# Row maxima carried to the operand rows within SBUF by SyncE, and one batch's expert results summed by 0/1 matmuls

## The diff under test

Row maxima: SyncE sends each parity's 24 rows of mT straight to the operand rows of qop, and the scratch tensor in DRAM is gone. ScalarE's next copy to the same mT waits for that transfer. Batch 3's experts: TensorE first puts x of the batch into the accumulator pvb by an identity matmul (hold_x). VectorE builds, for each expert, a 0/1 matrix of slots by tokens (take) and scales the expert's rows in one operation; TensorE multiplies the two into pvb (rejoin), and VectorE copies the sum to x. No rows of batch 3 go to token_rows.

```diff
+            def max_rows(L, s):                      # SyncE
+                b, g = divmod(s, NG)
+                sp.wait_ge(m_copied, L * STEPS + s + 1)
+                for par in range(2):
+                    row = par * HALF + MAX_ROW
+                    sp.dma_start(qop[row:row + 3, b % 2, 2 * g:2 * g + 2,:].rearrange("p j (i q) -> p (j i) q", i=NI),
+                                 mT[24 * par:24 * (par + 1), s % 2,:]).then_inc(m_in[g], 16)
...
-            def max_turn(L, s):                      # GpSimd
-                pool.wait_ge(m_copied, gs + 1)
-                pool.dma_start(scr_m[b, g], mT[:, s % 2,:]).then_inc(m_out[g], 16)
-            def max_rows(L, s):
-                pool.wait_ge(m_out[g], 16 * (L * B + b + 1))
-                src = scr_m[b, g].rearrange("(r part k) q -> r part k q", r=2, part=3)
-                for par in range(2):
-                    row = par * HALF + MAX_ROW
-                    pool.dma_start(qop[row:row + 3, b % 2, 2 * g:2 * g + 2,:].rearrange("p j (i q) -> p (j i) q", i=NI),
-                                   src[par]).then_inc(m_in[g], 16)
...
-                    act.wait_ge(m_out[gp % NG], 16 * (gp // NG + 1))
+                    act.wait_ge(m_in[gp % NG], 32 * (gp // NG + 1))
...
+            def hold_x():                            # TensorE
+                pe.wait_ge(x_done, RESIDUAL[1, 0, LAST] + 1)
+                pe.wait_ge(pv_copied, LAYERS * STEPS)
+                mm(pvb[:], ident[:], x[:, LAST * NI:,:].rearrange("p i c -> p (i c)"), start=True, stop=False)
+
+            def rejoin(e):
+                n = SENT * NE + e
+                pe.wait_ge(takes_ready, e + 1)
+                pe.wait_ge(y_ready, y_ops(n + 1))
+                for i in range(NI):
+                    last = mm(pvb[:, i * C:(i + 1) * C], takes[:, e, i * P:(i + 1) * P], y_rows[n % Y_BUFFERS][:, 0:C],
+                              start=False, stop=(e == NE - 1 and i == NI - 1))
+                last.then_inc(rejoined, 1)
...
+                if g == SENT:                        # VectorE, expert_turn
+                    V.scalar_tensor_tensor(out=y_rows[n % Y_BUFFERS][:, 0:C], in0=u[0:CAPACITY, 0, 0:C],
+                                           scalar=slot_w[:, e, LAST:LAST + 1], in1=gates[0:CAPACITY, B + LAST, 1,:],
+                                           op0=ALU.mult, op1=ALU.mult).then_inc(y_ready, 1)
+                    return
...
+            def take(e):
+                v.wait_ge(last_slots, 2)
+                V.tensor_scalar(takes[:, e,:], iota_t, home_f[:, e:e + 1], None, ALU.is_equal).then_inc(takes_ready, 1)
+
             def finish(b):
+                if b == LAST:
+                    v.wait_ge(rejoined, NE)
+                    v.wait_ge(x_done, RESIDUAL[1, 1, b])
+                    V.tensor_copy(xb.rearrange("p i c -> p (i c)"), pvb[:]).then_inc(x_done, 1)
+                    return
...
+    def kept(e):                                     # the order of stages
+        return [("expert_turn", SENT, e), ("take", e)]
...
+            out += [("dispatch", LAST, 0), ("dispatch", LAST, 1), ("hold_x",), ("slot_weights", LAST), ("last_tokens",)]
...
+    for e in range(NE + 2):
+        out += (hidden(SENT * NE + e + 1) if e + 1 < NE else []) + (outputs(SENT * NE + e) if e < NE else []) + \
+            (kept(e - 1) if 0 < e <= NE else []) + ([("rejoin", e - 2)] if e > 1 else [])
+        if e == NE:
+            out += [("bring", g) for g in range(SENT)] + [stage for b in range(LAST) for stage in (("finish", b), ("store", b))]
+    out += [("finish", LAST), ("store", LAST)]
```

More of the change, by code:

```diff
@@ L58 @@
 Y_BUFFERS = 4
+SENT = len(GROUPS) - 1
+LAST = B - 1
 REST = NE - 1
@@ L231, in build @@
         token_rows = nc.dram_tensor("token_rows", (2 * B * T, C), F32, kind="Internal").ap()
-        scr_m = nc.dram_tensor("scr_m", (B, NG, 48, P), BF16, kind="Internal").ap()
         ld_x = [sem(f"ld_x{b}") for b in range(B)]
@@ L254, in build @@
         reduced, msplit, m_copied = sem("reduced"), sem("msplit"), sem("m_copied")
-        m_out, m_in = [sem(f"m_out{g}") for g in range(NG)], [sem(f"m_in{g}") for g in range(NG)]
+        m_in = [sem(f"m_in{g}") for g in range(NG)]
         weights, pv_done, pv_copied = sem("weights"), sem("pv_done"), sem("pv_copied")
@@ L270, in build @@
         hidden1, yT_ready, y_ready = sem("hidden1"), sem("yT_ready"), sem("y_ready")
+        last_slots, takes_ready, rejoined = sem("last_slots"), sem("takes_ready"), sem("rejoined")
         homed = [sem(f"homed{k}") for k in range(Y_BUFFERS)]
@@ L292, in homes, with y_ops @@
             return sum(16 * len(GROUPS[m // NE]) for m in range(n % Y_BUFFERS, n + 1, Y_BUFFERS))
+        def y_ops(n):
+            return 2 * min(n, SENT * NE) + max(n - SENT * NE, 0)
         starts = {name: sum(n for _, n, _ in PACKS["rest"][:k]) for k, (name, _, _) in enumerate(PACKS["rest"])}
@@ L312, in weights_of @@
             return both[:, 0:FC[0] * P], both[:, FC[0] * P:2 * FC[0] * P].rearrange("p (k n) -> p k n", k=FC[0])
+        takes = pw[0:CAPACITY, 0:NE,:]
+        iota_t = pw[0:CAPACITY, NE,:]
         y_rows = [t[0:CAPACITY, k,:] for t in (full, rot) for k in range(2)]
@@ L468, in bring @@
             def bring(g):
+                assert g < SENT
                 for n in range(g * NE + NE - Y_BUFFERS, (g + 1) * NE):
@@ L479, in store @@
                 sp.dma_start(ov[b], x[:, b * NI:(b + 1) * NI,:]).then_inc(stored, 16)
-            work = dict(split_part=split_part, operands=operands, load_rest=load_rest, load_moe=load_moe,
+            work = dict(max_rows=max_rows, split_part=split_part, operands=operands, load_rest=load_rest, load_moe=load_moe,
                         rest_table_rows=rest_table_rows, blank_rows=blank_rows,
@@ L562, in expert_home @@
                 pool.wait_ge(slot_w_ready, GROUPS[g][-1] + 1)
-                pool.wait_ge(y_ready, 2 * (n + 1))
+                pool.wait_ge(y_ready, y_ops(n + 1))
                 for nth, b in enumerate(GROUPS[g]):
@@ L581, in lat @@
                 nc.gpsimd.tensor_tensor(lrstd[:], lve[:], negh[:], ALU.pow).then_inc(lat_rstd, 1)
-            def max_turn(L, s):
-                b, g = divmod(s, NG)
-                gs = L * STEPS + s
-                pool.wait_ge(m_copied, gs + 1)
-                pool.dma_start(scr_m[b, g], mT[:, s % 2,:]).then_inc(m_out[g], 16)
-            def max_rows(L, s):
-                b, g = divmod(s, NG)
-                pool.wait_ge(m_out[g], 16 * (L * B + b + 1))
-                src = scr_m[b, g].rearrange("(r part k) q -> r part k q", r=2, part=3)
-                for par in range(2):
-                    row = par * HALF + MAX_ROW
-                    pool.dma_start(qop[row:row + 3, b % 2, 2 * g:2 * g + 2,:].rearrange("p j (i q) -> p (j i) q", i=NI),
-                                   src[par]).then_inc(m_in[g], 16)
             def split_part(L, b, n, k):
@@ L611, in split_part @@
                         .then_inc(split[n], 1)
-            work = dict(far_rows=far_rows, clear=clear, stat=stat, lat=lat, max_turn=max_turn, split_part=split_part,
-                        max_rows=max_rows, scatter0=scatter0, gather0=gather0, scatter=scatter,
+            work = dict(far_rows=far_rows, clear=clear, stat=stat, lat=lat, split_part=split_part,
+                        scatter0=scatter0, gather0=gather0, scatter=scatter,
                         expert_home=expert_home)
@@ L1121, in expert_turn @@
                 n = g * NE + e
-                u = next_pair(y_ready, 2 * n + 1)
+                u = next_pair(y_ready, y_ops(n) + 1)
                 pe.wait_ge(yT_ready, n + 1)
@@ L1133, in _ @@
                         dispatch0=dispatch0, hidden0=hidden0_of, outputs0=outputs0, tokens=tokens, dispatch=dispatch,
-                        expert_hidden=expert_hidden, expert_out=expert_out, expert_turn=expert_turn)
+                        expert_hidden=expert_hidden, expert_out=expert_out, expert_turn=expert_turn, hold_x=hold_x, rejoin=rejoin)
             for name, *at in ORDER:
@@ L1545, in expert_turn @@
                 if n >= Y_BUFFERS:
-                    v.wait_ge(homed[n % Y_BUFFERS], homes(n - Y_BUFFERS))
+                    before_it = n - Y_BUFFERS
+                    if before_it < SENT * NE:
+                        v.wait_ge(homed[n % Y_BUFFERS], homes(before_it))
+                    else:
+                        v.wait_ge(rejoined, before_it - SENT * NE + 1)
+                if g == SENT:
[3 more added lines that the diff above has]
+                    return
                 bs = slice(GROUPS[g][0], GROUPS[g][-1] + 1)
@@ L1552, in expert_turn, with token_row, last_tokens @@
                 V.tensor_tensor(y, y, gates[0:CAPACITY, B:2 * B, 1,:][:, bs], ALU.mult).then_inc(y_ready, 1)
+            def token_row():
+                v.wait_ge(pv_done, LAYERS * STEPS)
+                V.scalar_tensor_tensor(out=iota_t.rearrange("p (a n) -> p a n", a=NE), scalar=float(T // NE),
```

(35 more changed lines are left out.)

## The program it belongs to

```python
probs = softmax(h @ Wr)
topk_probs, topk_experts = top_k(probs, 2)
# slot of a token in its expert's buffer, in the order of the tokens; over 80 is dropped
buf[expert, batch, slot] += h[token]
hid = relu(einsum('ebnc,ech->ebnh', buf, W1) + b1)
y = einsum('ebnh,ehc->ebnc', hid, W2) + b2
out[token] = sum over its two experts of y[expert, batch, slot] * prob
x = x + gb * out
```

```python
scores = einsum('bhqd,bhkd->bhqk', q, k) / sqrt(8)      # causal
out = einsum('bhqk,bhkd->bhqd', softmax(scores), v)
```

## Where the time went without the edit

| what | value |
| --- | --- |
| time, median of 3 runs | 670.09 us (669.05 to 670.68) |
| profiled execution, its own time | 671.1 us |
| profiled execution, span | 668.9 us |
| busy: PE, DVE, ACT, POOL | 516.6, 408.7, 320.0, 228.4 us |
| granted TensorE clock, mean of the span | 0.827 |
| 600 to 626 us: PE busy, granted clock | 25.42 us, 0.93 |
| 626 to 656 us: PE busy, granted clock | 28.55 us, 0.54 |

### Profiler output for the unedited kernel

The page is one execution under the profiler, slowest core; times in us unless marked ns, Lnnn a source line. Parts: engine busy times, 40 slices in busy tenths (PEclk is TensorE's granted clock), DMA queues, the critical chain, the costliest instruction groups (busy, mean ns, idle before and its releaser), DMA issues.

```text
span 668.9 us, 14974 instructions
## 1 busy us (share of the span) xinstructions
PE 516.6 (77%) x5665; PEld 332.2 (50%) x5665; DVE 408.7 (61%) x1158; ACT 320.0 (48%) x690; POOL 228.4 (34%) x291
## 2 busy tenths in 40 slices
PE   3775996878879997975687589967868878589991
PEld 2443554334446654653564256633434344268891
DVE  4677785687777676435966465687677762231314
ACT  1211564445467675750376357644545646235540
POOL 5003220112431365054235421154521621407752
PEclk9655798888799998995899789987898997779755
DMA  7464246773731442177235622662241100501133
GB/s 210 109 173 134 65 127 175 180 173 95 231 124 47 110 122 72 55 203 210 67 103 163 188 66 64 170 173 72 56 122 52 45 3 10 148 8 42 41 118 103
DMA packets 86983, 74.04 MB, mean 111 GB/s; under 512 B 10176, under 2 KB 79219, under 8 KB 86900
## 3 DMA queue, kind: packets, MB, share of 16 engines
q1 hardware_dynamic: 79744, 65.65, 35.4%
q0 software_dynamic: 7168, 7.44, 4.0%
HBM read 45.86 MB, written 30.79 MB: 115 GB/s over the span
## 4 chain that ended last, share of the span: by engine, by line
PE 44%; DVE 18%; DMA 17%; issue 8%; POOL 7%; ACT 4%; SPq 1%; POOLq 0%; DVEq 0%; ACTq 0%
PE pvb L983 8%; DMA scr_m<-mT 7%; DMA qop<-scr_m 5%; PE bank L1108 4%; PE bank L1116 4%; PE bank L959 4%; PE pair L1081 3%; PE bank L1070 3%; PE pair L930 3%; DMA kop<-scr_k 2%; PE pair L993 2%; DVE routed L1223 2%; POOL slot_rows L526 2%; PE bank L855 2%; DVE negmax L1307 2%
## 5 line engine op out<-in xcount | busy, mean ns | idle before, releaser
L687 ACT ACTIVATE pw<-bank 128x512 f32<-128x512 f32 x320 | 173.9, 598 | 103.6 <-PE bank L965 100.5
L983 PE MATMUL pvb<-pw,vaug 128*32 128x512 f32 (+3 forms) x1024 | 110.1, 507 | 3.1 <-ACT oT L709 2.7
L959 PE MATMUL bank<-qop,kop 55*128 55x384 bf16 (+3 forms) x512 | 74.6, 324 | 44.6 <-DMA qop<-scr_m 35.4
L1307 DVE TENSOR_REDUCE negmax<-pair 128x2 f32<-128x1024 f32 x64 | 78.2, 1222 | 46.5 <-PE pair L936 46.5
L930 PE MATMUL pair<-kop,qop 55*128 55x384 bf16 (+3 forms) x512 | 77.1, 335 | 33.1 <-DMA kop<-scr_k 20.4
L1309 DVE TENSOR_REDUCE negmax<-pair 128x2 f32<-128x768 f32 x64 | 61.3, 957 | 35.2 <-PE pair L936 33.9
L959 PEld LDWEIGHTS bank<-qop,kop 55*128 55x128 bf16 x512 | 25.8, 95 | 83.6 <-DMA qop<-scr_m 37.8
L588 POOL DMA_DIRECT2D scr_m<-mT x32 | 19.1, 598 | 127.9 <-ACT mT L697 127.9
L597 POOL DMA_DIRECT2D qop<-scr_m x64 | 34.1, 538 | 80.7 <-DMA scr_m<-mT 80.7
L936 PEld LDWEIGHTS pair<-bits,wide 64*128 64x128 bf16 x1024 | 49.2, 104 | 18.0 <-issue 8.5
L965 PEld LDWEIGHTS bank<-bits,wide 64*128 64x128 bf16 x1024 | 47.7, 101 | 15.5 <-issue 5.4
(11 more groups left out here) (219 smaller groups left out, 993.1 us busy)
## 6 DMA issues: line engine op xcount, KB each, us to landing
shared<-rest_rows SPq DMA_DIRECT2D x28, 321.0 KB
qop<-scr_q SPq DMA_DIRECT2D x64, 102.0 KB
scr_q<-parts SPq DMA_DIRECT2D x48, 128.0 KB, 2.9
scr_k<-parts SPq DMA_DIRECT2D x48, 128.0 KB, 2.4
kop<-scr_k SPq DMA_DIRECT2D x64, 96.0 KB
token_rows<-blank SPq DMA_DIRECT2D x1, 2048.0 KB
arrived<-slot_rows SPq DMA_DIRECT2D x4, 512.0 KB, 6.3
y_rows<-latent SPq DMA_DIRECT2D x16, 128.0 KB, 2.0
```

The source lines that it names most:

```text
L687: nc.scalar.activation(pw[:, (s % 2) * ST_UNITS + 2 * k + v,:], src[:], ACT.Exp, scale=SCALE)\
L959: mm(dst[v][:, c0:c0 + n], kop[rows, b % 2, 2 * g + pr, j * P:(j + 1) * P], qop[rows, b % 2, 2 * g + pr, j * P:T], start=True, stop=False)
L983: last = mm(pvb[32 * h:32 * h + 32, j * P:T], vaug[:, b * NI + j, col:col + 32], pw[:, (s % 2) * ST_UNITS + slot, c0:c0 + T - j * P], star ...
L1307: V.tensor_reduce(nm[:,:, pr, 3], u[:], AX, ALU.max, negate=True).then_inc(reduced, 1)
```

## Timing with the edit

The edit saved 0.52% of the run time.

The changed kernel took 666.66 us (median of 20 runs, 660.98 to 672.24), beside 668.96 us (662.93 to 674.9) of the kernel before; the ratio is 0.9948, with an interval of 0.9924 to 0.9973. That is a gain of half a per cent where 3.3% was forecast, and the time lies above the forecast range of 630 to 665 us.

The account below looks back on a forecast made before the run. The prediction took TensorE to bound both changed stretches, attention and tail. It summed 670.1 - 24 (row maxima) - 4 (GpSimd) + 6 (tail) = 648 us, with a range of 630 to 665 us.

Parts of the forecast that it names:

- 24 us gained in attention: Attention stage: the part of TensorE's 35.4 us wait for the row maxima expected back with one hop through DRAM fewer.
- 4 us from a GpSimd with less to issue: GpSimd, also serving scatters, gathers and operand splits: less held up without three issues per step (598 and twice 538 ns).
- 6 us lost in the tail: Tail: finish at 674.8 us against a span of 668.9 us, with the DRAM return and last two additions gone.
- TensorE is held up in attention by the operand rows with the row maxima: Attention, before the scores matmuls: 35.4 us of TensorE idle time ending with the transfer of the maxima, its largest stop.
- One landing instead of two: Attention: a row set needs one landing after the change, so most of the 35.4 us wait goes.
- a part of 11 us for all that might hold it back: Attention: the rest of 35.4 us beyond 24 us, kept for VectorE and ScalarE limits and SyncE's in-order queue.
- the strongest way to the other side: SyncE's order: max transfers stand behind its waits, attention gains nothing, 4 us of new stalls, 680 us; chance of slower 0.09.
- eight rejoins and the held x: Tail on TensorE: eight rejoins of 1.7 us (13.6 us) plus 1.7 us for holding x, last rejoin ending near 670.6 us.

## Review

### Why the prediction was wrong

The forecast was 648 us: 24 us gained in attention from a shorter wait for the row maxima, 4 us from a GpSimd with less to issue, and 6 us lost in the tail. Measured were 666.66 us, after 668.96 us. The main cause of the small gain is SyncE's queue. The change made the route of the row maxima shorter, from two hops to one, and at the same time put it behind SyncE's own bulk loads. In the changed kernel the maxima of one step lay ready at 123.4 us and were issued at 137.1 us, behind table rows, four operand loads and three stores of parts that SyncE had to issue first, and landed at 143.1 us; TensorE waited 10.6 us of that. The two hops of the kernel before took 14 us at the same spot, the one hop 19.7 us. Over the whole kernel TensorE's wait for these rows was 39.3 us, after 35.4 us before. With the same two transfers issued by GpSimd, and nothing else changed, it was 1.2 us and the kernel took 629.4 us instead of 666.66 us (by the traces 31 us of this in attention; the rest in the tail, the same in both kernels, where the clock stayed full to the end). That the changed kernel came out faster at all was luck: the gain of 0.5% came from the tail, the part that was forecast to lose.

The steps of the prediction, one by one:

- *TensorE is held up in attention by the operand rows with the row maxima, 35.4 us in all.* Right: with the wait down to 1.2 us, in one hop issued by GpSimd, the attention part was 30 us shorter.
- *One landing instead of two, so most of the 35.4 us go; 24 us come back.* This is the step that failed. It priced the hop that goes and gave the queue that the remaining one moves to no price beyond a part of 11 us for all that might hold it back; the wait did not fall at all, it went from 35.4 to 39.3 us. With the maxima sent by SyncE and the tail left as before, the kernel took 674.63 us, 0.8% over the kernel before (0.25% to 1.44%). With the one hop on GpSimd, the attention part got 30 us shorter (first expert matmul at 557.0 us, after 586.65 us), near to the 24 + 4 us: the size was right for a queue that is free. The prediction named the order of SyncE's queue as the strongest way to the other side and gave it too little weight. The trace of the kernel before shows it already: single loads of the q operands take SyncE 1.6 to 2.7 us to issue, against a median of 0.30 us.
- *GpSimd, relieved of three issues per step, gives back 4 us.* Nothing of it shows: GpSimd's busy time fell from 228 to 166 us, and the attention part came out 1.7 us longer. In the kernel at 629.4 us GpSimd keeps two of the three issues. No run shows what the relief alone is worth.
- *The tail loses 6 us, since eight rejoins and the held x are 15.3 us more of TensorE at 0.21 us a record.* Wrong in sign. With SyncE's route in both kernels, the new tail is 1.4% faster than the old one (0.9948 against 1.0084, intervals apart). Two things were missed. The 0.21 us is the time of a record at the half clock, 1.2 GHz, which the kernel before was granted in that stretch; the changed kernel was granted the full clock, 2.4 GHz, for most of it, a rejoin took 0.9 us instead of 1.7 us, and an expert with its rejoin 2.95 us instead of 3.55 us without one. And the old tail has a second limit just behind TensorE: GpSimd scatters the experts' rows to DRAM, one scatter every 1.22 us, 32 of them in the old tail and 24 in the new one. With the one hop by GpSimd the old tail stood at 74.7 us although its clock was up until 610 us, and the chain ran through the scatters, a landing of 5.9 us and the return of 3.9 us; the new tail took 70.9 us there. How much of the gain is the clock and how much the scatters is not shown.

Two things delayed the maxima on SyncE, and the larger was the time until the issue: 13.7 us in the step told above, before a landing of 5.1 us. The Trainium skill, page "DMA: Bandwidth & Descriptors", section "Issuing engines are not separate DMA queues", says that spreading transfers over issuing engines saves only the sequencer's time to issue them, usually small beside the transfer itself. Here that time was the larger part, and with the issuing engine changed and nothing else the kernel was 37 us shorter. The landing was longer too: issued by GpSimd, the same transfer landed in 2.0 us in the median (5.7 us at the most); behind SyncE's loads it took 4.6 to 5.4 us, but these are four late places picked out by the chain of waits, so the two figures are not like for like. The Trainium skill, page "DMA: Bandwidth & Descriptors", section "Queues, rings and completion order", says that each DMA engine takes turns between the rings of different queues, packet by packet, while the descriptors of one ring are taken in its order. These figures agree with it as far as they go; but another queue alone is no guard, for in the kernel before a hop to DRAM on GpSimd's queue took 8.4 us at the same spot, by the chain of waits.

What stays open is why the clock falls in the tail where it does. It fell at about 628 us before, at 647 us after, and at about 637 us with SyncE's route and the old tail, each time within about 2 us behind an idle stretch of TensorE (0.99, 1.35 and 0.99 us). But with the 0.99 us put back into the changed kernel, and in the old tail with the one hop by GpSimd, with and without extra work, the clock stayed at 1.00 behind an equal stretch. With 8 us of useless TensorE work added to that old tail the clock stayed up through all of batch 3's experts, but the tail was no shorter for it (74.9 us and 74.7 us). These are single profiled executions; a part of the spread of the kernel before (662.93 to 674.9 us) may come from this, which is not shown.

### What to carry to other kernels

A short transfer that the main engine waits for belongs on a queue that carries no bulk loads; before moving one, read the timeline of the queue that it moves to, for long issues and for what stands ahead of it in program order, not only the transfer's own landing time. Before adding the durations of a stretch, look at its granted clock, and do the sum at both clocks. And where a second limit stands close behind the busiest engine (here the scatters at 1.22 us each), work added to that engine can be free.

### What the runs showed of the hardware

- An issue on SyncE is not a fixed cost. The operand load of qop took 0.24 us at the least, 0.31 us in the median and 8.84 us at the most, right behind a store of 2 MB to DRAM; while it lasts, nothing behind it is issued.
- The two transfers of 24 rows of row maxima within SBUF took 0.74 us each to issue on SyncE and 0.60 us on GpSimd (medians), so GpSimd was not the dearer issuer.
- TensorE's granted clock stayed at 1.00 across an idle stretch of 0.99 us in three kernels (and of 1.36 us in a fourth), and fell within about 2 us behind a stretch of 0.99 us in two others.
- With the one hop by GpSimd and the old tail, seventy-two more matmul records of 128 columns, about 8 us of TensorE work, made the kernel no slower (630.78 us, beside 636.24 us without them).
